# Linear attention on 8 cores: eight of the sixteen token tiles transposed by DMA instead of on TensorE

### What does this kernel compute?

```python
xn = layernorm(x)
# attention part: 16 heads of 128
Q = relu(xn @ Wq.T + bq) * decay;  K = relu(xn @ Wk.T + bk) * decay;  V = xn @ Wv.T + bv
KV = einsum('bhnd,bhne->bhde', K, V);  Ksum = K.sum(axis=2)
out = einsum('bhnd,bhde->bhne', Q, KV) / (Q @ Ksum + 1e-6)
s = out @ Wo.T + bo
# feed-forward part, on the normalised rows of a second layernorm
f = layernorm(xn) @ sign(W).T * max(abs(W)) * gamma + beta
return x + s * silu(f)
```

### Which lines change?

Tiles 8 to 15 are no longer transposed on TensorE. SyncE issues one DMA with `transpose=True` for each, from `xn` to that tile's place in `XT`, when the tile has been normalised. The DMA of tile i-2 is issued behind the load of tile i, on the same queue; two semaphores, one for each parity of the tile, tell of its end. ScalarE waits for the transposing DMA of tile i-2 before it writes tile i (from tile 10 on) into the same `xn` buffer, and TensorE waits for it before the tile's first K unit. The two copies of each of these tiles from PSUM to `XT` go.

```diff
+            def transpose_x(i):
+
+                E.wait_ge(sem["xnd"], i + 1)
+                E.dma_start(out=XTv[:, :, i * 128:(i + 1) * 128], in_=xn[i % 2][:, :],
+                            transpose=True).then_inc(sem[f"xt{i % 2}_in"], 16)
+
             for i in range(8, TT):
                 E.wait_ge(sem["q_mm"], 5 + 2 * (i - 8))
                 E.wait_ge(sem["xnd"], i - NXF + 1)
                 load_x(i)
+                if i >= 10:
+                    transpose_x(i - 2)
+            transpose_x(TT - 2)
+            transpose_x(TT - 1)
...
                 E.wait_ge(sem["nm"], i + 1)
-                if i >= 2:
+                if i >= 10:
+                    E.wait_ge(sem[f"xt{i % 2}_in"], 16 * ((i - 8) // 2))
+                elif i >= 2:
                     E.wait_ge(sem["tr1"], i - 1)
...
                 q_out(2 * s)
                 q_out(2 * s + 1)
-                if s <= 12:
-                    trans_out(s + 3)
...
             for i in range(8, TT):
                 stats(i)
                 scales(i)
-                trans_out(i)
...
                 if a == 0:
-                    E.wait_ge(sem["tev"], TT)
-                    E.wait_ge(sem["tea"], TT)
+                    E.wait_ge(sem["tev"], 8)
+                    E.wait_ge(sem["tea"], 8)
...
             for u in range(4, NU):
                 q(u)
-                if u >= 11 and u % 2 and u < 27:
-                    transposes(8 + (u - 11) // 2)
...
-                    if dt == 0:
-                        E.wait_ge(sem["tea"], tc + 1)
-                        E.wait_ge(sem["tev"], tc + 1)
+                    if dt == 0 and tc >= 8:
+                        E.wait_ge(sem[f"xt{tc % 2}_in"], 16 * ((tc - 8) // 2 + 1))
```

More of the change, by code:

```diff
@@ L33 @@
     + [f"xr{i}_in" for i in range(4)] + [f"y{i}_out" for i in range(3)]
-    + ["cst", "idb", "exp", "epsd", "bn", "ag", "ln_sq", "rs", "nm", "xnd", "tr0", "tr1", "tea", "tev",
+    + ["cst", "idb", "exp", "epsd", "bn", "ag", "ln_sq", "rs", "nm", "xnd", "tr0", "tr1", "tea", "tev", "xt0_in", "xt1_in",
        "q_mm", "q_ev", "k_mm", "k_add", "k_rl", "v_mm", "v_ev", "kv_mm", "kv_ks", "kv_ev",
```

### What did one profiled run look like?

One profiled execution on the slowest core, in us unless ns is written; L12 is line 12 of the kernel. 1 busy time (PEld: TensorE's weight loads), 2 busy tenths in 40 slices (PEclk: granted clock), 3 DMA queues, 4 the chain that ended last, 5 costly groups with the idle time before them and its releaser, 6 DMA issues.

```text
span 882.1 us, 10996 instructions; the slowest of 8 cores (878.2 to 882.1 us)
## 1 busy us (share of the span) xinstructions
PE 831.8 (94%) x4179; PEld 391.8 (44%) x4179; DVE 375.2 (43%) x435; ACT 235.2 (27%) x296; POOL 35.9 (4%) x73
## 2 busy tenths in 40 slices
PE   0489999999999999999999999999988999999997
PEld 0344544444444444444444444444433444444443
DVE  3541443022680453424552334542357778044433
ACT  3472554111211112111111111111323444281000
POOL 1001100000100000000000000000030000000000
PEclk9999999999999999999999999999998999999999
DMA  8748995140600702405207015020089994154441
GB/s 210 223 97 195 230 240 100 28 69 0 95 14 1 108 1 45 64 1 69 40 0 108 2 27 81 1 96 1 1 162 248 237 248 156 42 198 143 144 159 79
DMA packets 19923, 87.34 MB, mean 99 GB/s; under 512 B 2208, under 2 KB 2336, under 8 KB 15776
## 3 DMA queue, kind: packets, MB, share of 16 engines
q0 software_dynamic: 9216, 33.56, 24.4%
q1 hardware_dynamic: 10656, 53.08, 18.8%
HBM read 111.80 MB, written 8.39 MB: 136 GB/s over the span
## 4 chain that ended last, share of the span: by engine, by line
PE 88%; DMA 6%; ACT 2%; DVE 2%; issue 2%; DVEq 0%; ACTq 0%; SPq 0%; POOLq 0%
PE pm L609 25%; PE pm L590 25%; PE pm L637 13%; PE pm L624 10%; PE pm L525 10%; DMA WS<-ws 2%; PE kvp L561 2%; DMA xf<-x 1%; PE pt L508 1%; ACT xn L261 1%; DMA WQ<-wq 1%; DMA m_cst<-consts 1%; PE pt L546 1%; PE pt L542 1%; DVE m_bst L346 1%
## 5 line engine op out<-in xcount | busy, mean ns | idle before, releaser
L609 PE MATMUL pm<-WV,XT 128*128 128x512 bf16 x1024 | 230.7, 379 | 0.0
L590 PE MATMUL pm<-WK,XT 128*128 128x512 bf16 x1024 | 223.8, 379 | 0.0
L590 PEld LDWEIGHTS pm<-WK,XT 128*128 128x128 bf16 x1024 | 100.0, 98 | 119.9
L609 PEld LDWEIGHTS pm<-WV,XT 128*128 128x128 bf16 x1024 | 98.4, 98 | 110.5
L525 PE MATMUL pm<-XT,WQ 128*128 128x512 bf16 x512 | 115.6, 385 | 3.0 <-DVE XT L360 2.6
L624 PE MATMUL pm<-x2T,SG 128*128 128x512 bf16 x512 | 115.2, 386 | 3.3 <-ACT SG L339 3.3
L637 PE MATMUL pm<-QO,WO 128*128 128x512 bf16 x512 | 111.0, 379 | 0.0
L374 DVE RECIPROCAL m_dd<-m_dd 128x512 f32<-128x512 f32 x32 | 107.3, 3353 | 3.6 <-DVE m_dd L371 0.5
L306 ACT ACTIVATE KS<-m_Kt,m_decf 128x512 bf16<-128x512 f32 x64 | 46.3, 723 | 194.6 <-DVE m_Kt L435 194.6
L435 DVE TENSOR_TENSOR m_Kt<-pm,m_bkB 128x512 f32<-128x512 f32 x64 | 44.1, 690 | 125.9 <-PE pm L590 125.9
L313 ACT CAST m_Vx<-pm 128x512 bf16<-128x512 f32 x64 | 37.7, 589 | 189.1 <-PE pm L609 185.8
(11 more groups left out here) (59 smaller groups left out, 324.2 us busy)
## 6 DMA issues: line engine op xcount, KB each, us to landing
xf<-x SPq DMA_DIRECT2D x16, 1024.0 KB, 11.5
WS<-ws SPq DMA_DIRECT2D x16, 1024.0 KB, 10.9
WQ<-wq POOLq DMA_DIRECT2D x16, 512.0 KB, 16.0
WK<-wk POOLq DMA_DIRECT2D x16, 512.0 KB, 15.7
WV<-wv POOLq DMA_DIRECT2D x16, 512.0 KB, 13.4
WO<-wo POOLq DMA_DIRECT2D x16, 512.0 KB, 45.0
xres<-xT SPq DMA_DIRECT2D x16, 512.0 KB, 4.3
yT<-outF SPq DMA_DIRECT2D x16, 512.0 KB, 2.9
```

The source lines that it names most:

```text
L590: m = E.matmul(out=pm[u % 4][:, :], lhsT=XT[:, kc * SEQ + tc * 128:kc * SEQ + (tc + 1) * 128], rhs=WK[:, kc * 512:(kc + 1) * 512], start=( ...
L609: m = E.matmul(out=pm[u % 4][:, :], lhsT=XT[:, kc * SEQ + tc * 128:kc * SEQ + (tc + 1) * 128], rhs=WV[:, kc * 512:(kc + 1) * 512], start=( ...
```

### How fast was the old version?

| | before |
|---|---|
| median of 3 runs | 883.45 us |
| profiled execution: time, span of its slowest core | 883.68 us, 882.1 us |
| TensorE matmuls (PE) busy in the span | 831.8 us (94%) |
| VectorE, ScalarE busy | 375.2 us, 235.2 us |
| chain that ended last: PE, DMA, ScalarE, VectorE | 88%, 6%, 2%, 2% |
| `xf<-x` loads | 16 of 1,024 KB, median 11.5 us to landing |
| `WQ<-wq` loads | 16 of 512 KB, median 16.0 us to landing |
| copies from the transposes' banks | L360 691 ns on VectorE, L266 1,008 ns on ScalarE (medians) |

### What did the forecast say?

TensorE was taken to bound the kernel where the change acts, in the Q stage. 883.45 us less 7.5 us of transposes and wait, plus 2 us of new waits, made about 878 us, range 875 to 915 us.

### Faster or slower?

Slower: a run takes 3.3% more time than it did.

The changed kernel takes 912.0 us (median of five runs, 909.37 to 920.3) against 883.45 us: 1.0326 times the time before, 95% interval 1.029 to 1.0362. One of the five, 920.3 us, ran in the chip's slower state (a die at a lower granted clock), and the ratio leaves it out. The forecast was 878 us. The profile after is that of a slowest core with a span of 910.1 us, 28.0 us more than before.

A forecast was written before the change was run, and what follows sets the result against it.

The forecast's parts named there:

- 2 us lost in new waits: Q stage: allowance of 2 us for new waits for weights or for a free buffer of normalised tiles.
- gain of 7.5 us on TensorE: Q stage: eight tiles' transposes leave TensorE, 8 x 0.89 = 7.1 us, with a 0.42 us wait 7.5 us, all on the path.
- one wait of 0.42 us: Q stage: TensorE once waited 0.42 us for the normalised tile; counted in the 7.5 us gain.
- price of 1.6 us a tile: Transposing DMA on SyncE's queue: 0.52 MB a tile at 320 GB/s takes 1.6 us, eight tiles 13 us.
- room of 17 us in the DMA engines: Before the K stage: DMA engines have some 25 us free, about 17 us once the stage is 7.5 us shorter.
- their landing is no risk: K stage: transposed tiles are needed only from its ninth unit, so their landing by itself is no risk.
- way to a slower kernel: Q stage: 5 us a transpose, 22 us over the room; ScalarE waits, holding Q copies; about 898 us; slower overall 0.42.
- worry about Q weights: Q stage: Q weights, 16 us to landing with about 21 us to spend, lose some of their slack.

### Why was the prediction wrong?

The main cause: the forecast of 878 us (7.5 us gained on TensorE, 2 us lost in new waits) priced a transposing DMA as if it had the engines to itself, and here it runs beside the weight loads. With the later Q weight loads left out and the first K weights loaded ahead of the transposes, all eight landed in 4.2 to 4.9 us on the profiled core and the kernel took 873.8 us; with the weights beside them a transpose took up to 42.8 us to land and the kernel took 912.0 us.

Two things make it slow beside weights. It is 2,048 packets of 256 bytes, and they take turns with weight packets of 4,096 bytes: from 92 to 112 us the engines served 913 packets of the transpose's queue and 894 of the weights', and in 4 us of that moved 0.05 MB of transpose to 0.66 MB of weights. And the packets of all these loads get long, up to 7.8 us for one. Plain copies in the same 256-byte pieces have the turns (323 packets to 377 of the weights' queue from 92 to 100 us) and not the long packets (1.6 us at most): with them the kernel took 891.3 us, with plain copies in 4,096-byte pieces 882.0 us. So the small packets are worth 9.3 us and the transposing a further 20.7 us, the larger part; why it makes packets long is not known.

On the turns the Trainium skill ("DMA: Bandwidth & Descriptors", section "Queues, rings and completion order") says that each DMA engine goes round robin between the queues that have work, one packet at a time. The 913 packets to 894 agree with this if its packets are those of the profile; the page has a packet hold several pieces (some 9 to 17 descriptors as a rule), and no run here shows whether the two are the same.

Point by point:

- **The gain of 7.5 us on TensorE (8 x 0.89 us and one wait of 0.42 us) was about right.** Without weights beside the transposes the K stage began at 160.80 us in place of 169.35, 8.6 us earlier, and TensorE never paused from 64 us on; 0.4 us of a wait for Q weights went with the loads.
- **The price of 1.6 us a tile was the step that failed.** It took bytes over the rate of large loads, 320 GB/s. Alone the size is only moderately off: 0.28 MB took 72.5% of 2 us, 1.45 us, or 193 GB/s, which makes 2.7 us a tile. The step left out what is in flight beside the transpose: in turns with weight packets 16 times as large its bytes went at 0.05 MB in 4 us. By the time that its packets took on the engines, a transpose cost 4.6 us; by its landing, 16.5 us in the median. On the speed alone, the Trainium skill ("Advanced Engine Details and Errata", section "X-Bar Transpose (TRN2)") says that "TRN2 transpose DMAs are as fast as regular DMAs"; here a plain copy of a tile in 4,096-byte pieces landed in 2.9 us at best and a transpose in 4.2 us at best, and beside weights 18.7 against 42.8 us at worst, so the measurement differs. Against plain copies in 256-byte pieces it differs beside weights alone: 4.1 us at best and 31.0 us at worst.
- **The room of 17 us in the DMA engines was counted over the stage, and the transposes are needed tile by tile.** The forecast said that their landing is no risk because K needs them late. It is ScalarE that needs them early: in this kernel it may not write tile i before tile i-2 has been read, and in the profile before it wrote tile 10 at 104.85 us, only 15 us after it had ended tile 8; it also copies the Q units out, in one order of work with this. It waited 47.7 us for transposes, TensorE 35.0 us for its copies, and the granted clock fell to 0.50 during the stall.
- **The way to a slower kernel was seen, its size was not.** The forecast named this very chain, in which ScalarE waits for a transpose and TensorE for ScalarE's copies, and at 5 us a tile, a guess that no row backed, gave 898 us; the range of 875 to 915 us holds the 912.0 us, while the forecast itself went the other way. The tile price by packets came to 4.6 us, but the time to 912 us, because the transposes did not merely fill free time at the end: their issue held SyncE for up to 22.5 us at a time, and the loads of x were issued behind them. A further pair of buffers for normalised tiles moved ScalarE's wait from the transposes to x and left the kernel at 908.1 us.
- **The worry about Q weights, a part of the 2 us of new waits, did not come true.** TensorE never waited for them in the changed kernel's slowest core. In the turns they are the side that moves the bytes, 0.66 MB to 0.05 MB in 4 us.

How the loss is made up shows when the DMA alone is varied, with the same bytes, queue and waits: a plain copy in 4,096-byte pieces, into a scratch buffer, took 882.0 us, one in 256-byte pieces 891.3 us, the transpose 912.0 us. The first of these is already no faster than the kernel before (0.9993, 0.9963 to 1.0023): on its profiled core the K stage began at 167.48 us, 6.7 us later than without weight loads. TensorE waited 2.6 us for Q weights there, and a granted clock down to 0.81 cost about 4.6 us (264 matmuls in 61.65 us; 57.1 us at the rate of the run without weights). Where the clock stayed at 1.00, on another core, K began at 161.57 us, so the same bytes beside the weights leave most of the forecast gain. Small packets cost 9.3 us. The last 20.7 us belong to transposing: its packets and those beside them are stretched. The 256-byte packets took 35.7 ns in the mean in place of 19.4 ns in the plain copies. In the trace's packet records from 84 to 176 us, 40 weight packets and 40 packets of x took over 2 us (at most 5.3 and 7.8 us) beside transposes; beside plain 256-byte copies none did (at most 1.6 us). It needs the weight queue: without weight loads no packet of x took over 2 us (at most 1.97 us). Why the engines stretch packets in this mix, and how the 20.7 us divide between that and the longer issue on SyncE, stays open. So does what it is about the weight loads, which come from another queue and turn float32 into bf16 on their way.

The K weights in flight account for some of it: with the four loads of the first K weights moved ahead of the transposes the change cost 16.2 us (908.4 against 892.2 us for the kernel before with the same move) in place of 28.5 us. That is a rough figure, since the kernel before with the move ran between 891.4 and 904.0 us. The Q weights are enough for the rest.

### What carries over to other kernels?

Price a DMA by its packets and by what is in flight beside it, not by bytes over a rate: ask how many packets it has, how large those of the other queues are, and in which stretch they meet. Even that would have under-priced this one, 9.3 us of some 30, so time a transposing DMA beside the traffic that it will meet. Then follow its completion to the first engine that needs it, not to the last: here a buffer's return, ahead of unrelated copies on an engine that works in order, and loads issued behind it on the same queue. A transpose that takes 0.89 us on the busiest engine, as here, may be cheaper than one that costs that engine nothing.

### What did the runs show of the hardware?

- The issue of a transposing DMA is not of fixed length: 1.3 to 3.2 us without weight loads, up to 29.1 us beside them (a plain copy in 256-byte pieces: 0.6 us as a rule, 12.1 us at most). The sequencer is held for that time, with all loads that follow on its queue.
- A transpose beside loads of x on its own queue is hardly slowed (4.2 to 4.9 us to landing on the slowest core, 8.4 us at most on any); beside weight loads from the other queue it is (up to 42.8 us).
- The granted clock fell to 0.81 in a stretch in which TensorE was busy for 8.00 of 8 us (91 to 99 us, with the plain 4,096-byte copies); it had been busy in the same way since 67 us. It was 1.00 in the same stretch without weight loads and on another core of the same run; why it fell was not tried.
